# Cross attention reordered by chunks, its values projected between the scores, and the turns of the column attention moved

## The diff under test

In both cross attentions a step now takes two units of the same 128-column chunk in different row tiles, with each unit's scores in a bank of its own, and two pairs of banks in turn. A chunk of the attended values is complete after two steps (mixed) or one step (plain); it is then copied, and its part of the output projection is issued within the loop. The residual goes into the output bank ahead of the loop's later steps. The turn of the probabilities now stands ahead of the matching product with the values. In `cross0` the queries are projected before the values, the value projection is spread between the scores, the value bias moves from VectorE to ScalarE, and each batch's masked values are copied in a step of their own. Most calls of `busy` in the cross attentions go. In `cross1` the masked keys are made before the norm. In the column attention the second scores of a quarter stand ahead of the turn of an earlier quarter, and VectorE reads the first average before the last row sums.

```diff
@@ column attention: TensorE, ScalarE, VectorE
             scores(q, 0)
             turn_scores(q - 1)
+            scores(q, 1)
             if q >= 2:
                 turn_probs(q - 2)
-            scores(q, 1)
         turn_scores(3)
         average(0)
         turn_probs(2)
+        core.busy(pe, 1, 3)
         average(1)
...
-        read_averages(1)
         read_probs(3)
-        for j in range(2, JS):
+        for j in range(1, JS):
             read_averages(j)
...
+        read_averages(0)
         row_totals(QUARTERS - 1)
-        for j in range(JS):
+        for j in range(1, JS):
             read_averages(j)
@@ CrossAttention
     def unit(self, w, i):
-        return w // 2, slice(w // 2 * self.unit_rows, (w // 2 + 1) * self.unit_rows), 2 * (w % 2) + i
+        c, u = divmod(2 * w + i, self.U)
+        return slice(u * self.unit_rows, (u + 1) * self.unit_rows), c
+
+    def completes(self, w):
+        return w * 2 // self.U if w >= 0 and (w + 1) * 2 % self.U == 0 else None
+
+    def read_scores(self, w):
+        return self.core.bank[:, 2 * (w % 2):2 * (w % 2) + 2, 0:4 * SB].rearrange("p i (u k) -> p i u k", u=4)
+
+    def attended(self, c):
+        return self.core.bank[:, 6 - c % 2, 0:P]
...
         def scores(w):
-            wait(pe, self.shifted, self.past + w - 3)
+            wait(pe, self.shifted, self.past + w - 1)
+            if self.mixed and w in (0, 4):
+                pe.wait_ge(self.q_back_ready if w else self.q_front_ready, 1)
+            if not self.mixed and w < 2:
+                pe.wait_ge(self.qT_done, w + 3)
             for i in range(2):
-                _, r, c = self.unit(w, i)
+                r, c = self.unit(w, i)
                 for b in range(2):
-                    mm = pe.matmul(bank[b * SB:(b + 1) * SB, w % 4, i * 4 * SB:(i + 1) * 4 * SB],
+                    mm = pe.matmul(bank[b * SB:(b + 1) * SB, 2 * (w % 2) + i, 0:4 * SB],
...
         def attend(w):
...
-            for i in range(2):
-                _, r, c = self.unit(w, i)
-                for b in range(2):
-                    for pair in range(2):
+            for b in range(2):
+                for pair in range(2):
+                    for i in range(2):
+                        r, c = self.unit(w, i)
+                        wait(pe, self.o_done, (self.once - 1) * KC + c - 1)
...
+        def output(c):
+            if c is None:
+                return
+            pe.wait_ge(self.o_done, (self.once - 1) * KC + c + 1)
+            mm = core.project(pe, bank[:, 7, :], self.wo, DM, start=False, source=self.oT, chunks=(c,))
+            if c == KC - 1:
+                mm.then_inc(self.out_done, 1)
...
-        self.project_turned(pe, 2, self.wq, core.xT, norm=norm).then_inc(self.q_done, 1)
+        self.project_turned(pe, self.q_bank, self.wq, core.xT, (0, 1), norm=norm)
         if self.mixed:
             self.mix_keys(pe)
+        self.project_turned(pe, self.q_bank, self.wq, core.xT, (2, 3), norm=norm).then_inc(self.q_done, 1)
+        if self.mixed:
+            self.project_values(pe, (0,), (0, 1))
+            for h in range(2):
+                pe.wait_ge(self.qT_done, h + 1)
+                for c in (2 * h, 2 * h + 1):
+                    mm = pe.matmul(bank[:, 4 + h, c % 2 * P:(c % 2 + 1) * P], self.mix[:, c, :], self.QT[:, c, :],
+                                   start=True, stop=True, skip_group_check=True)
+                mm.then_inc(self.q_mixed, 1)
+            self.project_values(pe, (0,), (2, 3))
+        else:
+            core.busy(pe, 7, 2)
+        pe.wait_ge(self.k_ready, self.once)
+        scores(0)
+        scores(1)
+        if self.mixed:
+            self.project_values(pe, (1, 2))
+            scores(2)
+            self.project_values(pe, (3,))
+            scores(3)
             self.mix_values(pe)
-            pe.wait_ge(self.qT_done, self.once)
-            ...
-        core.busy(pe, 5, 8)
-        ...
-        for w in range(3):
-            scores(w)
-        for w in range(self.W):
-            if w == 0:
-                core.busy(pe, 5, 6)
+            turn_probs(0)
+            pe.wait_ge(self.x_biased, 1)
+            core.residual(pe, bank[:, 7, :], True)
+            scores(4)
+            turn_probs(1)
+            scores(5)
+            turn_probs(2)
+            attend(0)
+            attend(1)
+        else:
+            pe.wait_ge(self.x_biased, 2)
+            core.residual(pe, bank[:, 7, :], True)
+            scores(2)
+            core.busy(pe, 5, 5)
+            scores(3)
+            turn_probs(0)
+            core.busy(pe, 5, 2)
+        for w in range(3 if self.mixed else 1, self.W):
+            attend(w - 1)
             if w + 3 < self.W:
                 scores(w + 3)
-            if w == 0:
-                core.busy(pe, 5, 10)
-            elif w == 1 and not self.mixed:
-                core.busy(pe, 5, 12)
             turn_probs(w)
-            if w > 0:
-                attend(w - 1)
+            output(0 if self.mixed and w == 3 else self.completes(w - 1))
         attend(self.W - 1)
-        ...
+        output(KC - 1)
@@ ScalarE
-        for w in range(3):
-            exponent(w)
+        exponent(0)
+        if self.mixed:
+            act.wait_ge(self.v_done, 1)
+            for c in range(KC):
+                ins = nc.scalar.activation(self.VT[:, c, :], bank[:, 6, c * P:(c + 1) * P], ACT.Identity, bias=self.biases[:, 1, c:c + 1])
+            ins.then_inc(self.vT_done, 1)
+        exponent(1)
         for w in range(self.W):
+            if not (self.mixed and w == 2):
+                read_attended(w - 1)
             read_probT(w)
-            if w + 3 < self.W:
-                exponent(w + 3)
-        ...
+            if self.mixed and w == 2:
+                read_attended(1)
+            if w + 2 < self.W:
+                exponent(w + 2)
+            if self.mixed and w < 2:
+                self.scalar_values(act, w)
+        read_attended(self.W - 1)
@@ program order
                 cross0.project_keys(pe)
-                cross0.project_values(pe, range(KC // 2))
                 norm_a0.turn(pe, (0, 1))
-                cross0.project_values(pe, range(KC // 2, KC))
-                norm_a0.turn(pe, (2, 3))
                 cross0.tensor(pe, norm_a0)
```

More of the change, by code:

```diff
@@ L622 @@
     NAMES = ("mix_step", "k_done", "v_done", "q_done", "v_read", "kT_done", "vT_done", "qT_done", "k_mixed", "v_mixed", "q_mixed", "k_ready",
-             "q_ready", "zeroed", "v_masked", "scores_done", "top_done", "shifted", "exp_done", "total_done",
+             "q_front_ready", "q_back_ready", "zeroed", "v_masked", "scores_done", "top_done", "shifted", "exp_done", "total_done",
              "inv_done", "prob_ready", "prob_turned", "probT_ready", "av_done", "o_done", "out_done",
@@ L628, in __init__ @@
         self.core, self.nc, self.mixed, self.before, self.small, self.mix = core, core.nc, mixed, before, small, mix
-        self.unit_rows = 32 if mixed else 64
+        self.unit_rows, self.q_bank = (32, 1) if mixed else (64, 2)
         self.places = 0 if mixed else 4
@@ L653, in __init__ @@
         (self.mix_step, self.k_done, self.v_done, self.q_done, self.v_read, self.kT_done, self.vT_done, self.qT_done, self.k_mixed, self.v_mixed,
-         self.q_mixed, self.k_ready, self.q_ready, self.zeroed, self.v_masked, self.scores_done, self.top_done, self.shifted,
+         self.q_mixed, self.k_ready, self.q_front_ready, self.q_back_ready, self.zeroed, self.v_masked, self.scores_done, self.top_done, self.shifted,
          self.exp_done, self.total_done, self.inv_done, self.prob_ready, self.prob_turned, self.probT_ready, self.av_done,
          self.o_done, self.out_done, self.x_biased) = core.cross_semaphores
-        self.once, self.past, self.norm = (1, 0, 0) if mixed else (2, DM // 32 // 2, 3)
+        self.once, self.past = (1, 0) if mixed else (2, DM // 32 // 2)
         block = core.stream.block
         self.wk = [block(BLOCK, (self.k_done, self.once)) for _ in range(2)]
-        self.wv = [block(BLOCK, (self.v_done, self.once)) for _ in range(2)] if mixed else [block(KC * P, (self.v_done, self.once))]
-        self.wq = [block(BLOCK, (self.q_done, self.once)) for _ in range(2)]
+        if mixed:
+            self.wq = [block(BLOCK, (self.q_done, 1)) for _ in range(2)]
+            self.wv = [block(BLOCK, (self.v_done, 1)) for _ in range(2)]
+        else:
+            self.wv = [block(KC * P, (self.v_done, 2))]
+            self.wq = [block(BLOCK, (self.q_done, 2)) for _ in range(2)]
         self.wo = [block(BLOCK, (self.out_done, self.once)) for _ in range(2)]
@@ L665, in unit, with project_turned @@
     def unit(self, w, i):
-        return w // 2, slice(w // 2 * self.unit_rows, (w // 2 + 1) * self.unit_rows), 2 * (w % 2) + i
-    def project_turned(self, pe, b, blocks, source, chunks=range(KC), norm=None):
+        c, u = divmod(2 * w + i, self.U)
[6 more added lines that the diff above has]
```

(106 more changed lines are left out.)

4 lines of the change are left out of this document (removed).

## What the kernel has to compute

```python
# x: (16, 64, 512), ctx: (16, 64, 512)
def L0_attn(tokens, weight_qkv, weight_proj):   # attention along axis 0 of x: 16 positions, causal
    ...                                         # 32 query heads, 8 key heads, head size 128
def L0_xattn(q, k, v, ...):                     # "mixed" in the kernel: 16 heads x 4 components
    qh, kh, vh = proj(q, Wq, bq), proj(k, Wk, bk), proj(v, Wv, bv)   # (b, 16, s, 8, 4)
    interfere = lambda x: x + 0.1 * amp[0] * einsum('bhsdi,hij->bhsdj', x, interference)
    qh, kh, vh = interfere(qh), interfere(kh), interfere(vh)
    weights = softmax(einsum('bhqdm,bhkdm->bhqkm', qh, kh) / sqrt(8), axis=3)
    return einsum('bhqkm,bhkdm->bhqdm', weights, vh).reshape(b, s, 512) @ Wo.T + bo
def L1_xattn(q, k, v, ...):                     # plain: 32 query heads, 8 key heads, head size 16
    w = softmax(Q @ K.T / sqrt(16)); return (w @ V).reshape(B, S, 512) @ Wo + bo
x = layernorm(x + L0_attn(x)); x = layernorm(x + L0_xattn(x, ctx, ctx)); x = layernorm(x + L0_ffn(x))
x = layernorm(x + L1_attn(x)); x = layernorm(x + L1_xattn(x, ctx, ctx)); x = layernorm(x + L1_ffn(x))
```

## Where the time went without the edit

| quantity | value |
|---|---|
| time, median of 3 runs (lowest to highest) | 382.62 us (382.42 to 404.84) |
| the profiled execution's own time | 383.23 us |
| its span on the slowest core (core 3) | 381.2 us, clock 0.982 of full |
| spans of all cores | 376.7 to 381.2 us |
| TensorE busy | 359.7 us (94%) |
| VectorE / ScalarE / GpSimd busy | 201.6 / 141.1 / 41.3 us |
| 61 to 90 us (column softmax and averages) | TensorE busy 23.76 of 29.00 us, clock 0.88 |
| 139 to 184 us (cross0) | TensorE busy 44.78 of 45.00 us, clock 1.00 |
| 296 to 323 us (cross1) | TensorE busy 26.83 of 27.00 us, clock 1.00 |

### Its profile

The page is one execution under the profiler, slowest core; times in us unless marked ns, Lnnn a source line. Parts: engine busy times, 40 slices in busy tenths (PEclk is TensorE's granted clock), DMA queues, the critical chain, the costliest instruction groups (busy, mean ns, idle before and its releaser), DMA issues. The chain is left out here.

```text
span 381.2 us, 6567 instructions; the slowest of 8 cores (376.7 to 381.2 us)
## 1 busy us (share of the span) xinstructions
PE 359.7 (94%) x2720; PEld 278.9 (73%) x2720; DVE 201.6 (53%) x375; ACT 141.1 (37%) x242; POOL 41.3 (11%) x43
## 2 busy tenths in 40 slices
PE   8899999689999999999999989999998999999983
PEld 7799987475566589877659888888877896544562
DVE  0333444659553543593442866766665452735673
ACT  1233232346434340645121334444434534313450
POOL 0000000200000011142101222222220140100000
PEclk9999999969999999999999989999999999999998
DMA  7999998024435777800366978899898701697700
GB/s 189 306 342 294 306 306 303 18 86 138 165 126 157 268 254 165 307 6 2 112 218 200 296 218 263 269 232 290 237 295 202 256 9 46 208 260 258 269 6 28
DMA packets 23532, 75.39 MB, mean 198 GB/s; under 512 B 4416, under 2 KB 4928, under 8 KB 23248
## 3 DMA queue, kind: packets, MB, share of 16 engines
q1 hardware_dynamic: 23360, 74.72, 63.6%
q10 hardware_dynamic: 144, 0.26, 0.3%
HBM read 74.71 MB, written 0.26 MB: 197 GB/s over the span
## 5 line engine op out<-in xcount | busy, mean ns | idle before, releaser
L106 DVE TENSOR_TENSOR w_lo<-w_raw,w_hi 128x1024 fp32r<-128x1024 f32 x45 | 55.5, 1264 | 17.7 <-ACT w_hi L101 17.6
L101 ACT CAST w_hi<-w_raw 128x1024 fp32r<-128x1024 f32 x45 | 45.5, 1044 | 12.9 <-DMA w_raw<-in_weights_dram 12.6
L155 PE MATMUL banks<-w_raw,xT 128*128 128x512 f32 (+2 forms) x96 | 38.8, 553 | 0.1
L1036 PE MATMUL banks<-xT,w_raw 128*128 128x128 f32 x256 | 32.3, 286 | 1.4 <-DVE l1a_by_sin L1169 1.3
L162 PEld LDWEIGHTS banks<-still 128*128 128x128 f32 x234 | 29.5, 204 | 4.2 <-issue 3.0
L1036 PEld LDWEIGHTS banks<-xT,w_raw 128*128 128x128 f32 x256 | 30.8, 200 | 2.0 <-DVE l1a_by_sin L1169 1.4
L343 PE MATMUL banks<-xT,w_raw 128*128 128x128 f32 x256 | 30.6, 276 | 1.8 <-DMA w_raw<-in_weights_dram 1.2
L343 PEld LDWEIGHTS banks<-xT,w_raw 128*128 128x128 f32 x256 | 29.8, 192 | 3.1 <-DMA w_raw<-in_weights_dram 1.8
L162 PE MATMUL banks<-still 128*128 128x128 f32 x234 | 30.9, 290 | 1.1 <-DVE still L539 1.1
L155 PEld LDWEIGHTS banks<-w_raw,xT 128*128 128x128 f32 x96 | 17.3, 190 | 18.6 <-issue 17.5
L412 PE MATMUL banks<-l0a_u,w_raw 128*128 128x512 f32 x64 | 28.7, 593 | 0.2 <-DVE l0a_u L581 0.2
(11 more groups left out here) (205 smaller groups left out, 652.7 us busy)
## 6 DMA issues: line engine op xcount, KB each, us to landing
w_raw<-in_weights_dram SPq DMA_DIRECT2D x128, 512.0 KB, 7.1
f_b<-in_f_b_dram SPq DMA_DIRECT2D x2, 1152.0 KB, 12.7
l0a_xkT<-in_xkT_dram SPq DMA_DIRECT2D x4, 512.0 KB, 16.0
w_raw<-in_weights_dram SPq DMA_DIRECT2D x3, 256.0 KB, 11.5
x_bo<-in_x_bo_dram SPq DMA_DIRECT2D x2, 256.0 KB, 8.0
xT<-in_xqT_dram ACTq DMA_DIRECT2D x1, 256.0 KB, 6.7
x<-in_x_rows_dram SPq DMA_DIRECT2D x1, 256.0 KB, 17.0
ctx_raw<-in_ctxT_dram SPq DMA_DIRECT2D x1, 256.0 KB, 15.6
```

Source lines behind the costliest of these rows:

```text
L101: self.nc.scalar.copy(self.w_hi[:, m % SPLIT_SLOTS, 0:w], self.raw[:, n % RAW_SLOTS, 0:w]).then_inc(self.hi_done, 1)
L106: dve.tensor_tensor(self.w_lo[:, m % SPLIT_SLOTS, 0:w], self.raw[:, n % RAW_SLOTS, 0:w], self.w_hi[:, m % SPLIT_SLOTS, 0:w].bitcast(F32), ...
L155: mm = pe.matmul(out, x[:, k, :], self.stream.columns(blocks[k // per_block], col, col + n), start=start and k == 0, stop=stop and k == KC ...
L1036: mm = pe.matmul(to[:, h * P:(h + 1) * P], stream.columns(self.wq[g][k // 2], col, col + HD), core.xT[:, k, :], start=k == 0 and h == 0, s ...
```

## Timing with the edit

The kernel now needs 3.6% less time.

The changed kernel takes 369.81 us (median of 4 runs, 366.87 to 388.48) against 382.58 us (median of 4 runs, 382.42 to 404.84). The medians differ by 12.8 us; with the longest run of each kernel left out the means are 368.83 and 382.53 us, 13.7 us apart, a ratio of 0.9642 with a 95% interval of 0.957 to 0.9714. The profiled execution took 370.04 us, with a span of 368.0 us on core 5 (before: core 3).

What follows compares the result with a forecast made beforehand. The prediction saw VectorE's softmax chain behind a TensorE kept busy partly by filler in the cross attentions, and copies bounding the column stage's end. Gains of 2, 4.5 and 2.5 us summed to 9 us: 373.5 us, range 367.5 to 379.5.

Steps and rivals of the forecast that it cites:

- the three terms: Predicted gains by stretch: cross0 net 2 us, cross1 4.5 us, column attention 2.5 us, in sum 9 us.
- a first maximum some 4 us earlier: cross0: the values leave the stretch ahead of the scores, so the first maximum comes some 4 us earlier.
- 2.7 us less behind the last reciprocal: cross0 tail: about a quarter of the 3.60 us projection stays behind the last step, shrinking the tail by about 2.7 us.
- a loop longer by 4 to 5 us: cross0 loop: expected to lengthen by 4 to 5 us, leaving a net gain of 2 us there.
- the reasons given for the loop: cross0: products wait for the preceding turn's copy; ScalarE exponentials queue behind value biases, value copies and turned probabilities; 4 to 5 us.
- fillers and end together as 9 us: cross1: fillers and tail offer 9 us; the softmax chain, its length unchanged, keeps half, so 4.5 us gained.
- the projection's 2.7: Projection tail: about a quarter of each 3.60 us projection stays behind the last step; 2.7 us less, stated for cross0.
- The 0.7 us at the second average: Column attention: the 1.89 us wait for VectorE shortens by 0.7 us.
- So did the clock: Column attention: the low clock after the VectorE wait, where the average took 1.69 us, may go.
- VectorE's copies do bound its end: Column attention: the run of ten copies bounds the stage's end and starts some 2.5 us earlier.
- The way to a slower kernel: Both cross loops: without fillers TensorE's clock falls, adding some 15 us, ending near 388 us; slower by over 2%: chance 0.05.

## Review

### Why the prediction was right, and where its sizes were off

**The main cause.** The kernel is 13.7 us faster mainly since, in the two cross attentions, useful work took the place of filler matmuls (whose result nobody reads) inside the softmax loops and left the ends of the stretches: cross1 -5.9 us, cross0 -3.4 us on the core that set the time (-6.1 at full clock). The column attention's -4.6 us has causes of its own, told below. That the fillers alone are not the gain was shown: the kernel before without them kept cross1 at 28.7 to 29.1 us (29.25 with them) and lengthened cross0 from 43.83 to 44.3 or 48.6 us, because TensorE then waited 2.46 us and ran in part at half clock. That the moved work matters was shown too: the changed kernel with its output projection behind the loop took 25.4 us for cross1 instead of 23.4, and in cross0 16.8 us instead of 14.8 from the first product with the values to the next norm. What the new place of the value projection is worth was not tested alone; the traces show the first maximum of cross0 4.91 us earlier.

**The total.** 373.5 us was predicted, by gains of 2 us in cross0, 4.5 us in cross1 and 2.5 us in the column attention. The time was 369.81 us: the direction, the mechanism and the range held, and each of the three terms was too small (measured 3.4, 5.9 and 4.6 us).

**cross0: mechanism right.** Predicted were a first maximum some 4 us earlier, 2.7 us less behind the last reciprocal, and a loop longer by 4 to 5 us. Measured on the slowest core: 4.91 us, 3.64 us, and a loop longer by 5.13 us (18.67 to 23.80 us). But the reasons given for the loop, waits for the copy of a turn and on ScalarE's queue, can explain only half: on a core at full clock it is longer by 2.48 us (21.15 us), and since the value projection, the residual and three chunks of output projection now stand in it too, what lengthens it was not taken apart. The other 2.65 us is half clock: after a wait of 0.85 us for the masked values five of eight cores ran 6.6 us at 1.2 GHz. That the loop came out near the forecast 4 to 5 us is in part luck. With four filler matmuls in that wait four cores at full clock from the start, in two such kernels, all kept 2.4 GHz there and took 37.8 us; without them six of ten such cores fell. That points to the wait, on few cores.

**cross1: the end was mis-sized.** The prediction took fillers and end together as 9 us and let the softmax chain keep half. The chain kept its 9.4 us, as said, and began 1.03 us earlier; the end behind it lost 4.84 us, and not only the projection's 2.7. By undoing each alone, the moved projection is worth 2.0 us and the alternating tiles 0.75 us. The traces divide the 4.84 us so: 2.47 us are the projection; 1.31 us that the last probabilities no longer wait for a TensorE that ran late (scaled by 311.26 + 1.04 = 312.30 us and turned at 313.67 before, 304.81 and 304.87 after); 0.53 us the turn, its copy and the last product; and 0.53 us the step from there to the projection, where a copy of all chunks (0.59 us) and the residual stood and now a copy of one chunk stands (0.27 us). The last three were not in the prediction's sum, and they were not undone one by one.

**Matmuls in other tiles: not in the sum.** The prediction let every step keep its matmul times. A product in cross0 fell from 1.08 to 0.64 us, and with the order of its matmuls put back cross0 took 1.54 us more from the first product to the next norm. The Trainium skill, "TensorEngine Tiling (Array Packing)", Key Properties, has this as a rule: different tiles load weights and multiply independently. The traces agree, with 0.89 us when the tile changes once in a step and 0.64 us when it alternates. A step's scores, now in two row tiles and two column tiles, fell from 1.08 to 0.66 us as well; what that is worth was not tested.

**Column attention: a term was left out.** The 0.7 us at the second average came as said, 3.43 to 2.72 us. So did the clock: 10 us around it had a granted clock of 0.66 before, and 9 us there have 1.00 after, with three filler matmuls added in that wait. From the second average to the first value matmul the stretch fell from 13.68 to 11.29 us. VectorE's copies do bound its end, as said: in both traces the first value matmul starts 0.1 us behind the last of them, which comes 4.6 us earlier in the stretch. What the sum lacked is the new place of the second scores: put back behind the turn, they cost 1.5 us, because VectorE waited 1.16 us for them while TensorE waited 0.56 us for GpSimd.

**The way to a slower kernel.** The clock falling in both loops was put at some 15 us. It fell in cross0 alone, on five of eight cores, and cost 2.65 us; in cross1 the granted clock after is 1.00 through all 23.4 us, with one wait of 0.91 us ahead of its first scores (core 5) and none above 0.37 us in its loop, where seven filler matmuls were kept.

### What to carry to other kernels

Filler matmuls that keep TensorE's clock up mark places for useful work: look for projections that stand at a stage's end, and cut them so that a piece is ready in every step. Take the fillers out only where such a piece goes in, and read the clock of each gap that remains, on every core. When small matmuls fill part of the array, let consecutive ones change tiles.

### What the runs showed of the hardware

- The same wait of 0.85 us, with the same work ahead of it, was followed by 6.6 us at half clock on five cores and by none on three. The Trainium skill, "TensorE: Matmul & The Clock Gate", Part 1 (the clock gate), says that the clock follows how busy TensorE has been; the runs agree as far as they go (four of four cores at full clock stayed up with the wait filled, four of ten with it open), but whether a gap of this size costs anything differs by core, and why is open.
- A spell at half clock in cross0 lasted 6.6 us with the projection in the loop, and at least 20 us on one core with the projection behind it; another core had none in its loop there.
- A step's product of 16 instructions took 1.08 us with all in one tile, 0.89 us with one change of tile half way, and 0.64 us with the tile alternating, at the same shapes; between the last two the order alone differs.
